# A two-layer attention kernel: another opening, and the normalisation on another engine

**Profiler page.** How to read it: one execution, slowest core, us unless ns; L and a number is a source line. 1 busy time by engine, 2 the same in 40 slices (tenths; PEclk the granted TensorE clock), 3 DMA queues, 4 the chain that set the end, 5 groups by cost and what they waited for, 6 DMA issues and landing times.

```text
span 318.9 us, 5848 instructions; the slowest of 8 cores (313.1 to 318.9 us)
## 1 busy us (share of the span) xinstructions
PE 281.1 (88%) x1966; PEld 180.1 (56%) x1966; DVE 214.1 (67%) x740; ACT 181.6 (57%) x363; POOL 100.7 (32%) x146
## 2 busy tenths in 40 slices
PE   0079999899999799999999999998987989888983
PEld 0046685666765478857565656784743443435463
DVE  0569899778303898789577747598478697783054
ACT  1027579575766334466766594715766563658840
POOL 1430058395949100484929392002000000000000
PEclk9999999999999969999999999999798766795998
DMA  6916372231022022022220000000000000000002
GB/s 142 301 48 163 105 198 69 69 95 40 2 68 66 0 70 68 0 76 62 70 66 2 2 5 0 2 2 2 3 3 0 2 2 3 0 6 1 4 0 68
DMA packets 10717, 15.04 MB, mean 47 GB/s; under 512 B 1344, under 2 KB 5696, under 8 KB 10688
## 3 DMA queue, kind: packets, MB, share of 16 engines
q1 hardware_dynamic: 9072, 12.39, 13.7%
q10 hardware_dynamic: 1616, 2.28, 2.6%
HBM read 5.49 MB, written 0.52 MB: 19 GB/s over the span
## 4 chain that ended last, share of the span: by engine, by line
PE 68%; DVE 18%; issue 6%; ACT 4%; DMA 3%; POOL 1%; DVEq 0%; ACTq 0%; POOLq 0%
PE bank L1176 9%; PE bank L1122 7%; DVE bank L852 7%; PE bank L1123 6%; PE bank L1280 4%; PE bank L1079 4%; PE bank L1230 4%; PE bank L1094 3%; DMA x_b<-x_dram 3%; PE bank L1138 2%; PE bank L985 2%; PE bank L1025 2%; PE bank L986 2%; PE bank L987 2%; ACT probs L648 2%
## 5 line engine op out<-in xcount | busy, mean ns | idle before, releaser
L852 DVE CUSTOM_DVE_ANT_0 bank<-bank,res,s_null 128x128 f32<-128x128 f32 (+3 forms) x128 | 62.6, 555 | 6.0 <-PE bank L1079 5.4
L852 DVE CUSTOM_DVE_ANT_0 bank<-bank,res 128x512 f32<-128x512 f32 (+3 forms) x128 | 58.5, 525 | 10.9 <-PE bank L1094 9.9
L635 ACT ACTIVATE probs<-bank 128x384 f32<-128x384 f32 (+1 forms) x96 | 44.8, 532 | 20.5 <-PE bank L1123 20.0
L648 ACT ACTIVATE probs<-bank 128x384 f32<-128x384 f32 (+1 forms) x96 | 42.3, 542 | 8.2 <-PE bank L1138 7.9
L1122 PE MATMUL bank<-q_two,k_lead 128*128 128x256 f32 (+2 forms) x128 | 42.1, 345 | 0.4 <-DVE rowmax L852 0.3
L473 POOL TENSOR_SCALAR_AFFINE_SELECT probs<-probs 128x256 f32<-128x256 f32 x64 | 24.2, 407 | 48.6 <-ACT probs L635 48.5
L1123 PE MATMUL bank<-q_max,k_rest 128*128 128x256 f32 (+2 forms) x128 | 39.0, 323 | 0.0
L1176 PE MATMUL bank<-probs,v 128*64 128x512 f32 (+3 forms) x256 | 38.1, 439 | 0.0
L487 POOL TENSOR_TENSOR key_sum<-key_sum,probs 128x512 f32<-128x512 f32 (+1 forms) x32 | 33.4, 1043 | 2.5
L487 POOL TENSOR_TENSOR key_sum<-probs 128x768 f32<-128x768 f32 x16 | 29.3, 1832 | 1.7
L1122 PEld LDWEIGHTS bank<-q_two,k_lead 128*128 128x128 f32 x128 | 24.0, 188 | 8.7 <-issue 5.3
(11 more groups left out here) (178 smaller groups left out, 484.8 us busy)
## 6 DMA issues: line engine op xcount, KB each, us to landing
q_two<-q_rest SPq DMA_DIRECT2D x32, 128.0 KB, 2.4
q_max<-q_max SPq DMA_DIRECT2D x16, 256.0 KB, 2.4
probs<-stg_dram SPq DMA_DIRECT2D x4, 512.0 KB, 5.2
res<-res_dram ACTq DMA_DIRECT2D x1, 576.0 KB, 7.2
x_b<-x_dram SPq DMA_DIRECT2D x2, 256.0 KB, 11.6
probs<-stg_dram ACTq DMA_DIRECT2D x1, 512.0 KB, 13.9
wout<-wout_dram ACTq DMA_DIRECT2D x1, 512.0 KB, 16.1
q_max<-max_t SPq DMA_DIRECT2D x32, 4.0 KB
```

What stands on the lines that cost most here:

```text
L635: nc.scalar.activation(probs0[:, h % GH, a:b], ps[:, 0:b - a], ACT.Exp, scale=float(D0) ** -0.5).then_inc(drained(stp), 1)
L648: nc.scalar.activation(probs1[i][:, j, a:b], ps[:, 0:b - a], ACT.Exp, scale=float(D1) ** -0.5).then_inc(drained(name), 1)
L852: last = v.tensor_tensor_reduce(ps[:, at:at + w], ps[:, at:at + w], R("maskq")[:, T - w:T], 1.0, s_null[:, h, qb:qb + 1] if layer == 0 els ...
```

**Starting point.**

- median of 3 runs: 318.42 us
- profiled execution: 320.6 us, span of its slowest core 318.9 us
- spans of the 8 cores: 313.1 to 318.9 us
- mean granted TensorE clock: 0.936 to 0.951 of full speed
- PE busy: 281.1 us (88%)
- DVE busy: 214.1 us (67%)
- ACT busy: 181.6 us (57%)
- POOL busy: 100.7 us (32%)

**Task.**

```python
def _layernorm(x, axis=-1, eps=1e-05):
    m = jnp.mean(x, axis=axis, keepdims=True)
    v = jnp.var(x, axis=axis, keepdims=True)
    return (x - m) / jnp.sqrt(v + eps)

# layer 0, attention
q = (x @ Wq).reshape(b, n, HEADS, DIM_HEAD).transpose(0, 2, 1, 3) * scale
kv = x @ Wkv
kv = jnp.concatenate([jnp.broadcast_to(null_kv, (b, 1, DIM_HEAD)), kv], axis=1)
sim = jnp.einsum('bhid,bjd->bhij', q, kv)          # masked: causal, null key always seen
attn = jax.nn.softmax(sim.astype(jnp.float32), axis=-1)
out = jnp.einsum('bhij,bjd->bhid', attn, kv.astype(jnp.float32))

# the whole
xn = _layernorm(x, axis=-1)
s = _L0_attn_ref(xn, L0_attn_Wq, L0_attn_Wkv, L0_attn_null_kv, L0_attn_Wout)
g = _silu(_L0_ffn_ref(xn, L0_ffn_w_gate, L0_ffn_w_up, L0_ffn_w_down))
x = x + s * g
xn = _layernorm(x, axis=-1)
s = _L1_attn_ref(xn, L1_attn_W_qkv, L1_attn_b_qkv, L1_attn_W_proj, L1_attn_b_proj)
g = _silu(_L1_ffn_ref(xn, ...))
x = x + s * g
```

**Change tried.** The arrays x, out, Wout and w_down are laid out so that each partition's data is one long row in HBM. Of the weights, the identity is loaded by itself first, and Wq comes in two transfers and is split in two steps (2 of 8 head pairs, then 6). The null key's product with Wq, until now a multiplication on GpSimd and a reduction on VectorE, becomes eight products on TensorE (qn) of a transposed copy of Wq, which is loaded too. The row maximum starts from -3e38 in place of the null score; a new step on VectorE takes the larger of both and rounds it, and GpSimd's difference and the transpose use this rounded value, so one row is sent in place of two, and the subtraction of mt goes away, in both layers. The normalisation is x * rstd + (-mean * rstd) on ScalarE; VectorE makes the second term. Fifteen products on zeros (heat) stand at the start; all warm steps of before go, and one of three products comes late. ORDER is new as a whole; its first lines are shown.

```diff
-    ln.0@0 nx.0@0 cut.0@0 xt.0@0:6 warm.3.0@0:1 cut.2@0 kv@0:4 vs@0:6 prep0.0@0:1 sm.0.0.0@0:24 prep0.1@0:5
-    sm.0.0.1@0:31 warm.8.5@0:0 sm.0.1.0@0:06 sm.0.1.1@0:53 cut.1@0 null@0:2 sm.0.0.2@0:40 sm.0.1.2@0:67 warm.8.7@0:1
-    gate.0@0:1 max.0.0@0 warm.1.1@0:6 mt.0.0@0:6 prep0.2@0:5 warm.3.3@0:2 sm.0.2.0@0:07 prep0.3@0:3 up.0@0:5
+    ln.0@0 heat.12.0@0:1 nx.0@0 xt.0@0:3 heat.3.1@0:4 cut.0@0 kv@0:3 prep0.0@0:4 cut.4@0 sm.0.0.0@0:63 prep0.1@0:1
+    qn@0:0 sm.0.0.1@0:27 sm.0.1.0@0:04 sm.0.1.1@0:72 sm.0.0.2@0:15 cut.1@0 sm.0.1.2@0:03 null@0:6 vs@0:5 max.0.0@0
+    gate.0@0:7 mt.0.0@0:6 prep0.2@0:3 sm.0.2.0@0:74 prep0.3@0:2 up.0@0:1 sm.0.3.0@0:70 st.0.0.0@0:4 gate.1@0:6
...
-            sp.dma_start(x[0][:], xv[0]).then_inc(x_loaded[0], 16)
-            sp.dma_start(stage[:, 0:1024], stg_d[:, 0:1024]).then_inc(wq_loaded, 16)
+            sp.dma_start(x[0][:], x_d[0]).then_inc(x_loaded[0], 16)
+            sp.dma_start(stage[:, 0:2 * P], stg_d[:, 0:2 * P]).then_inc(wq_loaded[0], 16)
+            sp.dma_start(stage[:, 2 * P:1024], stg_d[:, 2 * P:1024]).then_inc(wq_loaded[1], 16)
...
-                    for c in range(2):
-                        src = (max_t0[:, g % 2] if layer == 0 else max_t1[i][:, g % tops1[i]])[:, c, :].bitcast(F32)
-                        if layer == 0:
-                            for odd in range(2):
-                                r, top = slot(GH * g + odd), (0 if odd else D0) + c
-                                sp.dma_start(q_max[top:top + 1, r:r + 2, :].bitcast(F32), src[8 * odd:8 * odd + 8]).then_inc(q_rows[i][g], 16)
-                        else:
-                            sp.dma_start(q1_st[i][24 + c:P:32, g % groups1[i], :].bitcast(F32), src).then_inc(q1_rows[i][g], 16)
+                    if layer == 0:
+                        for odd in range(2):
+                            r, row = slot(GH * g + odd), (0 if odd else D0)
+                            sp.dma_start(q_max[row:row + 1, r:r + 2, :].bitcast(F32),
+                                         max_t0[8 * odd:8 * odd + 8, g % 2, :].bitcast(F32)).then_inc(q_rows[i][g], 16)
+                    else:
+                        sp.dma_start(q1_st[i][24:P:32, g % groups1[i], :].bitcast(F32),
+                                     max_t1[i][:, g % tops1[i], :].bitcast(F32)).then_inc(q1_rows[i][g], 16)
...
+            nc.gpsimd.memset(wgu_rest[:].bitcast(F32), 0.0).then_inc(idle_made, 1)
             nc.gpsimd.memset(half_neg[:], -0.5).then_inc(setup_g, 1)
...
-                        nc.gpsimd.tensor_tensor(by_null, stg("wq").rearrange("p (h d) -> p h d", h=H),
-                                                null_row.unsqueeze(1).broadcast_to([P, H, D0]), ALU.mult).then_inc(by_null_made, 1)
...
-            nc.scalar.dma_start(res[:, 0:RES0], res_d[:, 0:RES0]).then_inc(res0_loaded, 16)
-            nc.scalar.dma_start(rows_in, st2_d).then_inc(null_row_loaded, 16)
+            nc.scalar.dma_start(res[:, 0:P], res_d[:, 0:P]).then_inc(ident_loaded, 16)
+            nc.scalar.dma_start(res[:, P:RES0], res_d[:, P:RES0]).then_inc(res0_loaded, 16)
+            nc.scalar.dma_start(stage[:, 1024:2048], stg_d[:, 1024:2048]).then_inc(nullsel_loaded, 16)
+            nc.scalar.dma_start(wq_turned, stg_d[:, 5120:6144].rearrange("p (c n) -> p c n", c=H // 2)).then_inc(wqt_loaded, 16)
+            nc.scalar.dma_start(rows_in, st2_d).then_inc(rows_loaded, 16)
+            nc.scalar.dma_start(wout[:], wout_d).then_inc(wout_loaded, 16)
             nc.scalar.dma_start(res[:, RES0:NRES], res_d[:, RES0:NRES]).then_inc(late_loaded, 16)
-            nc.scalar.dma_start(stage[:, 1024:2048], stg_d[:, 1024:2048]).then_inc(null_loaded, 16)
-            nc.scalar.dma_start(wout[:], wout_d.rearrange("(c p) n -> p c n", p=P)).then_inc(null_loaded, 16)
...
+                elif kind == "nx":
+                    layer = stp[1]
+                    act.wait_ge(mean_made[layer], count(i, mean_made[layer], 1))
+                    for n in range(NB):
+                        last = nc.scalar.activation(xn[i][:, n, :], x[i][:, n, :], ACT.Identity, scale=rstd[:, n:n + 1],
+                                                    bias=mean_off[:, n:n + 1])
+                    last.then_inc(xn_made[layer], 1)
...
-            def null_keys():
-
-                dve.wait_ge(res0_loaded, 16)
-                dve.wait_ge(by_null_made, 1)
-                setup(v.tensor_reduce(R("vs")[:, D0:D0 + H], by_null, mybir.AxisListType.X, ALU.add))
-                dve.sem_inc(vs_made, 1)
...
-                    for n in range(NB):
-                        last = v.tensor_scalar(xn[i][:, n, :], x[i][:, n, :], mv[:, n, 0:1], rstd[:, n:n + 1],
-                                               ALU.subtract, ALU.mult)
-                    last.then_inc(xn_made[layer], 1)
+                    v.scalar_tensor_tensor(mean_off[:], mv[:, :, 0], -1.0, rstd[:], ALU.mult, ALU.mult).then_inc(mean_made[layer], 1)
...
-                                                          s_null[:, h, qb:qb + 1] if layer == 0 else -3e38, ALU.add, ALU.max,
+                                                          -3e38, ALU.add, ALU.max,
...
-                    v.tensor_tensor(tops[:, 1, :], bank(stp)[0:GH * NB, 0:P], tops[:, 0, :].bitcast(F32),
-                                    ALU.subtract).then_inc(drained(stp), 1)
+                elif kind == "max":
...
+                    own = s_null[:, GH * g:GH * g + GH, :].rearrange("p (b a) n -> p b a n", a=2)
+                    found = rowmax0[:, GH * (g % 2):GH * (g % 2) + GH, :].rearrange("p (a b) n -> p b a n", a=2)
+                    top = top0[:, GH * (g % 2):GH * (g % 2) + GH, :].rearrange("p (a b) n -> p b a n", a=2)
+                    v.tensor_tensor(top, own, found, ALU.max).then_inc(top_made, 1)
...
+            def turned_null_product():
...
+                for p in range(H // 2):
+                    at = P * p + 2 * H
+                    last = mm(bank("qn")[:, 0:H], wq_turned[:, p, :], stg("nullsel")[:, at:at + H], start=p == 0, stop=p == H // 2 - 1)
+                last.then_inc(filled("qn"), 1)
...
+                if kind == "heat":
+
+                    pe.wait_ge(idle_made, 1)
+                    pe.wait_ge(drained(stp), nth(i, stp))
+                    for _ in range(stp[1]):
+                        last = mm(bank(stp)[:], wgu_rest[:, 0, 0], wgu_rest[:].rearrange("p a c n -> p (a c n)")[:, 0:T], start=True, stop=True)
+                    last.then_inc(heated, 1)
```

More of the change, by code:

```diff
@@ L113 @@
[L113 to L127, removed]
@@ L138 @@
[L138 to L142, removed]
@@ new lines @@
+    st.0.3.2@0:4 sm.0.4.0@0:06 prep0.5@0:3 sm.0.4.1@0:15 mt.0.1@0:4 av0.0.0@0:6 sm.0.4.2@0:37 av0.0.1@0 cut.3@0
+    av0.1.0@0:2 av0.1.1@0 sm.0.5.0@0:57 sm.0.5.1@0:01 den.0@0:4 st.0.4.0@0:2 st.0.5.0@0:5 st.0.4.1@0:7 st.0.6.0@0:3
+    st.0.5.1@0:6 st.0.4.2@0:2 ln.0@1 sm.0.5.2@0:15 st.0.7.0@0:3 st.0.6.1@0:6 st.0.5.2@0:7 st.0.7.1@0:5 st.0.6.2@0:1
+    max.0.2@0 gate.2@0:0 st.0.7.2@0:6 prep0.6@0:5 av0.2.0@0:3 prep0.7@0:2 sm.0.6.0@0:70 av0.2.1@0 mt.0.2@0:1
+    sm.0.6.1@0:03 av0.3.0@0:6 sm.0.7.0@0:72 av0.3.1@0 sm.0.6.2@0:07 sm.0.7.1@0:53 up.2@0:1 den.1@0 st.0.8.0@0:0
@@ new lines @@
+    st.0.8.1@0:5 st.0.9.0@0:6 sm.0.7.2@0:73 nx.0@1 st.0.9.1@0:0 st.0.10.0@0:7 st.0.8.2@0:0 st.0.9.2@0:1 st.0.10.1@0:3
+    st.0.11.0@0:2 st.0.10.2@0:3 max.0.3@0 av0.4.0@0:5 st.0.11.1@0:2 xt.0@1:1 mt.0.3@0:0 st.0.11.2@0:6 down@0:3
+    av0.5.0@0:2 av0.4.1@0 av0.5.1@0 prep0.0@1:0 den.2@0 st.0.12.0@0:7 st.0.12.1@0:6 st.0.13.0@0:5 st.0.12.2@0:2
+    st.0.13.1@0:3 st.0.14.0@0:7 st.0.13.2@0:0 gate.0@1:5 st.0.14.1@0:2 st.0.15.0@0:7 st.0.15.1@0:1 st.0.14.2@0:6
+    prep0.1@1:7 st.0.15.2@0:3 up.0@1:2 kv@1:6 av0.6.0@0:0 av0.6.1@0 av0.7.0@0:3 sm.0.0.0@1:52 sm.0.0.1@1:07 av0.7.1@0
@@ new lines @@
+    st.1.0.0@0:1205 ex.1@0:3 av0.6.0@1:6 st.1.0.1@0:7021 av0.6.1@1 up.2@1:7 av0.7.0@1:1 sm.1.1.1@0:3207 av0.7.1@1
+    ex.2@0:5 den.3@1 denc@1 ex.3@0:0 sm.1.1.2@0:2165 lt@1:7 down@1:2 rt@1:4 st.1.0.2@0:0635 con.0@0:1 norm.0@1:7
+    norm.1@1:4 prep1.2@0:03 norm.2@1:7 out0.0@1:4 norm.3@1:5 ex.4@0:1 mt.1.1@0:6 norm.4@1:2 out0.1@1 ex.5@0:1
+    norm.5@1:3 out0.2@1 norm.6@1:1 ex.6@0:0 ex.7@0:6 norm.7@1:5 out0.3@1 sm.1.2.0@0:3205 out0.4@1 out0.5@1
+    sm.1.2.1@0:0361 out0.6@1 out0.7@1 av1.0.0@0:7 con.1@0:1 ln.1@1 av1.0.1@0 nx.1@1 st.1.1.0@0:1536 st.1.1.1@0:5704
@@ new lines @@
+    st.1.1.0@1:3624 sm.1.2.2@1:7531 sm.1.3.2@0:6570 st.1.1.1@1:4213 prep1.3@1:56 mt.1.2@1:7 mt.1.3@0:2 st.1.1.2@1:4105
+    con.1@1:7 sm.1.3.0@1:2643 av1.1.0@1:1 av1.1.1@1 sm.1.3.1@1:2074 st.1.2.0@1:6531 st.1.2.1@1:2650 warm.3.3@0:3
+    st.1.3.0@0:3412 sm.1.3.2@1:6750 st.1.2.2@1:3674 ffo@1:5 mt.1.3@1:2 st.1.3.1@0:1306 av1.2.0@1:4 st.1.3.2@0:2173
+    av1.2.1@1 st.1.3.0@1:6502 av1.3.0@0:3 st.1.3.1@1:1675 av1.3.1@0 st.1.3.2@1:1067 tr.0@0:5 tr.1@0:1 tr.2@0:4
+    av1.3.0@1:3 av1.3.1@1 tr.3@0:6 tr.0@1:4 tr.1@1:2 att@0:0 tr.2@1:3 tr.3@1:7 proj@0:4 att@1:0 proj@1:2
@@ L189, in __init__ @@
                 self.unit[name, i] = (b, uses[b])
```

(89 more changed lines are left out.)

147 lines of the change are left out of this document (78 added, 69 removed).

**Forecast.** The prediction saw two limits: an opening of 24 us where almost nothing runs, then full TensorE. 318.4 less 8.6 (opening) less 1 (later VectorE savings) plus 1 (risks) gave 309.8, predicted as 310 us, range 304.5 to 315.5.

**Outcome.** The edit cost 3.3% of the run time.

The changed kernel takes 330.11 us (median of 4 runs, 327.02 to 330.18) beside 318.84 us for the kernel before in the same runs: slower, ratio 1.033 with a 95% interval from 1.029 to 1.037. The forecast was 310 us.

A forecast was written before the change was run, and what follows sets the result against it.

The forecast's parts named there:

- worth 2.2 us: Opening: normalisation as four ScalarE activations of some 0.3 us plus 0.1 us for the mean term, replacing VectorE's 3.54 us.
- a gain of up to 1 us: Behind the opening: VectorE loses twelve subtractions and three normalisations, gains eight small maxima; 1 us at most.
- the 0.3 us: Opening normalisation: estimated time of each of four ScalarE activations, a small one taking 0.25 us.
- 8.6 us: Opening: sum of the gains from earlier x, normalisation on ScalarE, Wq cut in part, and null key and vs moved.
- reach the end whole: From 60 to 180 us TensorE is full, so the opening's 8.6 us should survive if VectorE keeps up.
- the 4 us that I took for it: Opening: x, loaded as long rows ahead of most other loads, expected some 4 us earlier, from a 9.72 us wait.
- The remainder of Wq, 1.24 us: Opening: VectorE's work on the rest of Wq, said to precede TensorE's first useful product, 1.24 us.
- The 1.4 us for Wq: Opening: only a quarter of Wq is cut before the first products, a gain of about 1.4 us.
- the 1 us for the null key: Opening: null-key product and reduction leave GpSimd and VectorE, and vs moves off the front; about 1 us.
- a risk of 1 us: Whole kernel: 1 us off for extra products, more loading, bank waits and a clock at 0.94 from 60 to 120 us.
- a way to the other side: Earlier, longer clock drop plus new bank waits in the full stretch eat the gain, ending at 320 us; slower: 0.06.

**Why the prediction was wrong.**

**Main cause.** The normalisation was moved to ScalarE, and at two of the three later normalisations TensorE waits for ScalarE's exponentials, which then start later. With the normalisation back on VectorE and all else of the change kept, the kernel took 321.55 us in place of 330.11 us; that is 8.6 us of the 11.3 us by which the change is slower (330.11 less 318.84). In the mean span of the 8 cores, which is steadier than the slowest core, it is 8.0 us (324.7 less 316.7; the kernel before has 316.1). Two kernels with the normalisation on VectorE divide it: with four activations of unread data on ScalarE at the three later places the mean span grew by 5.0 us (to 321.7 us; the time to 328.93 us), and with a wait of ScalarE for the statistics there, without the work, by 2.0 us (to 318.7 us; the time to 322.71 us). The work of the three places is 5.0 us as well (1.65 us each). It is not spread evenly: the whole of ScalarE's part costs 2.7 us in the stretch of the first later normalisation, 0.7 us in that of the second and 4.6 us in that of the third, where ScalarE also waits 1.99 us for the statistics (core 2).

**The step that failed.** The prediction counted the move to ScalarE as a gain alone: in the opening four activations of about 1.2 us in place of VectorE's 3.54 us, worth 2.2 us, and behind it three more normalisations saved on VectorE, part of a gain of up to 1 us. ScalarE's work and waiting at these three places it put at nothing; they cost 8.0 us. Neither gain came either.

- VectorE's price of 3.54 us was not its own. In the trace of before, GpSimd's product for the null key runs at the same time. Two lines of the timeline of its slowest core, and the line of the tile (duration ns min/median/max):

```profile
13.28 2.34 POOL L506 TENSOR_TENSOR probs<-probs,o 128x1024 f32<-128x1024 f32 x1
13.35 3.54 DVE L786 TENSOR_SCALAR xn_b<-x_b,mv,rstd 128x128 f32<-128x128 f32 x4 [1.20 <-POOL rstd L462]
L786 DVE TENSOR_SCALAR xn_b<-x_b,mv,rstd x16: 329/434/2353, 13.3 to 221.2; 128x128 f32<-128x128 f32 x16
```

  The first of the four took 2.353 us, and the second started at 15.62 us, when the product of 2.34 us beside it ended; the shortest of the 16 took 0.33 us. The Trainium skill, "SBUF — State Buffer", section "Who interferes with whom", says that tensor_scalar in a two-port mode and a GpSimd operation lock each other out of a shared port pair for a whole instruction. The trace agrees in the equal 2.34 and 2.35 us; the mode itself no run shows. With the product moved to TensorE and the normalisation on VectorE the four take 1.80 us in the opening and 1.23 us later. The other part of the change had already removed what ScalarE was to save: on core 2 the transposes of x start at 8.9 us with ScalarE, where x is there at 4.2 us, and at 9.2 us with VectorE, where it is there at 4.5 us: 4.7 us behind x both times, so ScalarE saved nothing in the opening.
- ScalarE's four blocks cost 1.65 us, 0.41 us for each, not the 0.3 us that I took from a copy of 16x128 in 0.25 us. The Trainium skill, "ScalarE: Activation LUTs", section "Rules for kernel authors", has some 0.3 us for an activation with a pointer bias and 0.83 ns per element, an estimate of 0.41 us for 128 elements. The trace agrees, with 1.65 us for four.
- The three later normalisations were put down as a gain on VectorE, which had idle time there (35.16 us busy of 60 in the stretch from 60 to 120 us before), and not as work on ScalarE, which is waited for. At the last of them TensorE waited 4.54 us for exponentials, and 1.22 us with VectorE doing it; at the first of them it waited 1.7 us, and with VectorE not at all (core 2 of each).

**The clock is part of the loss.** On core 2 the stretch of the third place takes 26.9 us with ScalarE and 21.3 us with VectorE. Of these 5.6 us (4.6 us in the mean of the cores) 3.3 us are the longer wait of TensorE (4.54 less 1.22). Behind the wait the granted clock falls. Busy time by stretch on core 2, with the granted clock in the third column from the right; changed kernel:

```profile
220.00:230.00 10.00, 5.46 (x62) 2.53 (x61) 4.22 (x17) 4.18 (x9) 1.84 (x3) 0.87 0.01 2
230.00:240.00 10.00, 9.08 (x45) 6.69 (x42) 3.88 (x11) 6.29 (x14) 0.00 (x0) 0.62 0.00 1
```

and with the normalisation on VectorE:

```profile
220.00:230.00 10.00, 7.81 (x85) 4.36 (x84) 7.14 (x29) 5.92 (x14) 1.87 (x3) 1.00 0.01 2
230.00:240.00 10.00, 9.42 (x64) 5.10 (x63) 6.07 (x12) 7.35 (x15) 0.00 (x0) 1.00 0.01 2
```

TensorE was busy 5.46 us in place of 7.81 us in the first stretch, and did 45 products in place of 64 in the second at 0.62 of the full clock. The same shows at the first place: behind the wait of 1.7 us, core 2 of the changed kernel has 0.53 in the stretch from 77 to 80 us:

```profile
77.00:80.00 3.00, 2.71 (x11) 2.71 (x12) 0.00 (x0) 1.71 (x4) 0.80 (x3) 0.53 0.00 0
```

How much of the 8.0 us is clock was not isolated.

**The opening gave less than 8.6 us, and it did not reach the end whole.** I expected 8.6 us from the opening. On core 2 the first scores start at 16.2 us after against 24.2 us before, which is 8.0 us, near my number by luck. The load of x gave more than the 4 us that I took for it: on the slowest cores VectorE waits 4.3 us for it in place of 10.5 us. The normalisation on ScalarE gave none of its 2.2 us: on core 2 the transposes stand 4.7 us behind x in place of 6.4, and as close with VectorE. The remainder of Wq, 1.24 us, did not stand ahead of all useful work of TensorE, which transposed x from 16.99 us on. The 1.4 us for Wq and the 1 us for the null key are for the larger part work that was moved behind the first scores: the cutting of the other three quarters takes 0.48 and 0.97 us in the chain of the changed kernel's slowest core. By the first maxima the gain is 5.8 us on core 2 and 4.9 us in the mean of the 8 cores.

I let this gain reach the end whole, since TensorE is full from 60 us on. It does not. In the changed kernel with the normalisation on VectorE the first scores start at 16.1 us and the first maxima are transposed at 31.9 us on core 2, 15.8 us later; before, the two are 10.2 us apart (24.2 and 34.4). In that stretch this core runs at the low level of the clock (1.2 GHz). With the normalisation on VectorE:

```profile
15.00:20.00 5.00, 4.09 (x15) 3.19 (x15) 4.58 (x10) 3.31 (x6) 0.00 (x0) 0.50 0.89 283
20.00:25.00 5.00, 3.54 (x18) 2.96 (x20) 2.80 (x12) 2.67 (x5) 0.00 (x0) 0.50 1.01 254
25.00:30.00 5.00, 5.00 (x26) 4.78 (x25) 4.53 (x19) 0.28 (x1) 0.00 (x0) 0.50 0.35 108
```

and before, same core:

```profile
20.00:25.00 5.00, 4.27 (x17) 2.97 (x16) 2.70 (x6) 2.05 (x4) 0.00 (x0) 1.00 0.00 0
25.00:30.00 5.00, 5.00 (x31) 3.58 (x30) 4.94 (x16) 4.37 (x7) 0.00 (x0) 1.00 0.73 170
```

The same kernel on core 6, same execution:

```profile
15.00:20.00 5.00, 4.09 (x28) 3.43 (x27) 4.59 (x10) 4.41 (x8) 0.00 (x0) 0.84 0.86 272
20.00:25.00 5.00, 3.47 (x18) 2.84 (x17) 5.00 (x24) 1.58 (x3) 0.00 (x0) 0.50 1.01 234
25.00:30.00 5.00, 4.21 (x25) 3.11 (x23) 3.53 (x13) 1.67 (x5) 0.22 (x1) 0.93 0.39 120
```

Its first scores start at 15.9 us and its first maxima are transposed at 28.3 us, 12.4 us later in place of 15.8 us: the same instructions differ by 3.4 us between two cores. Core 2 was granted 0.50 from 15 to 30 us, core 6 0.84, 0.50 and 0.93. The other 2.2 us against before (12.4 less 10.2) were not divided; the moved work is in them.

The column of the granted clock reads 1.00 at the start of some traces although the products are slow there. On core 2 before, TensorE's first three products of 128x512 take 628 ns and the later ones some 390 ns; under the old step list with the parts of the change (normalisation on VectorE) eight such products still take 628 ns from 22.5 us on, in a stretch that reads 1.00:

```profile
L1025 PE MATMUL bank<-wq_lead x3: 628/628/797, 17.5 to 18.6; 128*128 128x512 f32 x3
L1025 PE MATMUL bank<-wq_lead x8: 387/397/497, 26.0 to 27.7; 128*128 128x512 f32 x8
L1053 PE MATMUL bank<-wq_lead x8: 628/628/793, 22.5 to 25.7; 128*128 128x512 f32 x8
```

The Trainium skill, "TensorE: Matmul & The Clock Gate", section "What's actually happening", calls the low clock the default that activity releases; the trace agrees in so far as TensorE's first long products are slow in both kernels (628 ns before, and 628 ns for the first products on zeros of the change). So both kernels pay a start at the low level, and an earlier start puts other work into it. I had the clock as a risk of 1 us and as a way to the other side, in the middle of the kernel and not in its opening.

**The new step list is not the main cause.** It was my strongest suspect. With everything of the change under the old list the kernel took 333.17 us, and 321.98 us with the normalisation on VectorE. But neither list carries the early x to the end. With the normalisation on VectorE, the mean of the 8 cores reaches the first maxima (their copy by ScalarE) at 29.6 us under the new list, at 33.9 us under the old one and at 33.7 us in the kernel before. From there to the fourth of the twelve groups of maxima the new list takes 52.7 us, the old one 49.1 us and the kernel before 48.9 us: the new list gains 4.1 us in the opening and gives 3.8 us of it back before 85 us. Under the old list nothing is gained by the first maxima. On one of its cores the null-key products (3.23 us) and eight warm products at the low clock (3.71 us) stand in the chain.

**What stays open.** Without the ScalarE part the change is still 0.5% slower than the kernel before (ratio 1.005, 1.001 to 1.010), though its first scores come 8 us earlier. Where the gain goes is told above for the stretch up to 85 us; which part of the new list costs the 3.8 us there, and another 2.3 us up to the tenth group (91.9 and 33.1 us in place of 90.2 and 32.5), was not isolated.

**What to carry to other kernels.**

Before work is moved to another engine, look at each place where it will run, and not only at the one that made you move it: an engine with a low busy share (ScalarE, 57%) can still be the one that TensorE waits for at that place, and then its work goes into the critical path: 5.0 us of it cost 5.0 us in the mean span here. Ask also whether the slow row is slow by itself; here the 3.54 us were for the larger part the neighbour's, and the neighbour was leaving anyway. And an earlier start of TensorE is worth its full time only if the work behind it is granted the high clock and was not merely moved to a later place; here 8.0 us at the first scores were 5.8 us at the first maxima. The mean span of all cores can show a difference of 2 us that the time of the slowest core hides.

**What the runs showed of the hardware.**

- A tensor_scalar of VectorE on 128x128 that started 0.07 us behind the start of a GpSimd product of 2.34 us took 2.353 us; the shortest of the 16 took 0.33 us.
- An activation of 128x128 with a scale and a bias per partition takes 0.48 us, and four take 1.65 us; VectorE's equivalent has four in 1.23 us.
- One kernel, one execution, two cores: 3.6 us between them at the first maxima (31.9 and 28.3 us), 3.4 us of it behind the first scores. The granted clock of the opening differs from core to core.
- A product of 128x512 takes 628 ns at the low level of the clock and some 390 ns at the high one. At the start of a trace the column of the granted clock can read 1.00 while the products take 628 ns.
- Behind a wait of TensorE of 4.54 us the granted clock was 0.62 in the stretch from 230 to 240 us, and behind one of 1.68 us it was 0.53 in the stretch from 77 to 80 us (changed kernel, core 2).
- Fifteen products on zeros ahead of the transposes did not hold the high clock: in the changed kernel core 2 has 0.50 in the stretch from 20 to 25 us, and the kernel without them takes 328.51 us beside 330.11 us, ratios to the kernel before of 1.029 and 1.033 with intervals that overlap, and mean spans of the cores of 324.9 and 324.7 us.
